# Spectral attention loop: joined VectorE operations, one reciprocal for key and value, fp32 projections, GpSimd left out

## What was changed

GpSimd does no work in the loop. VectorE takes over the sum of squares (one operation of three tiles), all complex products (two tiles to an operation where it can, with one factor broadcast) and the low part of the result (one operation). The product key times value needs only the product of the two divisors, so one reciprocal of two tiles serves key times value, and query. ScalarE takes over the normalization of the rows, adds the small constant to the magnitudes of value and query, and runs Sqrt, Ln, Exp and the high part on joined tiles. The projections are plain fp32 matmuls with unsplit weights and rows (two for each output tile where six were), and the low part of the rows is no longer made. The output product stays split, with one wait for both parts. The sign of the inverse matrix is turned. The split buffers of the later stages are allocated after this stage, and the setting of their zero columns in the stage before is gone. The semaphore declarations are left out here, and removed lines too, since they stand in the listing above; all is less indented than in the kernel.

```diff
         dve.wait_ge(s_std, 1)
         dve.reciprocal(rstd[:, :], rstd[:, :]).then_inc(s_ready, 1)
+        dve.wait_ge(s_ready, 1)
+        dve.scalar_tensor_tensor(out=offset[:, :], in0=chip.mv[:, :, 0], scalar=-1.0, in1=rstd[:, :], op0=ALU.mult, op1=ALU.mult).then_inc(s_prep, 1)
         dve.wait_ge(s_ld, 16 * 8)
         dve.tensor_copy(inv_hi[:], inv_raw[:]).then_inc(s_prep, 1)
...
+        dve.wait_ge(s_prep, 2)
         dve.tensor_tensor(inv_lo[:], inv_raw[:], inv_hi[:].bitcast(F32), ALU.subtract).then_inc(s_prep, 1)
         for n in range(3 * KT):
             w, mt = n // KT, n % KT
...
             dve.wait_ge(s_wf, n + 1)
...
+            dve.tensor_copy(w_nyq[:, mt, w:w + 1], p_j[n % 4][:, D:D + 1]).then_inc(s_prep, 1)
+            dve.tensor_copy(w_f[:, mt, w], p_j[n % 4][:, 0:D]).then_inc(s_we, 1)
         dve.memset(w_nyq[:, :, 3:4], 0.0).then_inc(s_prep, 1)
...
 xn = sb("xn", [P, BT, D])
...
+x_full = sb("x_full", [P, 2, KT, BLK])
+sq = sb("sq", [P, 3, 2, BLK])
+kq = sb("keys_queries", [P, 2, 2, 2, BLK])
+value = sb("values", [P, 2, 2, BLK])
 mag = sb("mag", [P, 3, BLK])
...
+div = sb("divisors", [P, 2, BLK])
+rec = sb("rec", [P, 2, BLK])
+m_re = sb("m_re", [P, 2, BLK])
+m_im = sb("m_im", [P, 2, BLK])
 cum = sb("cum", [P, 2, BLK])
+o = sb("o", [P, 2, BLK])
...
+        def projections(i, ns):
+            pe.wait_ge(s_xf, KT * (i + 1))
             for n in ns:
                 w, ri = ORDER[n // 2], n % 2
...
+                if 6 * i + n >= 4:
                     pe.wait_ge(s_fk, 6 * i + n - 3)
...
+                for k in range(KT):
+                    mm = pe.matmul(p_j[(6 * i + n) % 4][:, :], w_f[:, k, w, ri * P:(ri + 1) * P], x_full[:, i % 2, k], start=(k == 0), stop=(k == KT - 1))
+                mm.then_inc(s_pj, 1)
...
+        for i in range(2):
+            for kt in range(KT):
+                transposes(i, kt)
+            if i == 0:
+                nyquist(0)
+        projections(0, range(6))
+        for i in range(NB):
+            if i + 1 < NB:
+                projections(i + 1, range(4))
             nyquist_sums(i)
...
+            if i + 1 < NB:
+                projections(i + 1, (4, 5))
                 nyquist(i + 1)
...
+            if i + 2 < NB:
                 transposes(i + 2, 0)
...
+            if i:
+                outputs(i - 1)
+            if i + 2 < NB:
                 transposes(i + 2, 1)
...
         outputs(NB - 1)
...
+        def rows(i, first=False):
+            if not first:
+                act.wait_ge(s_tr, KT * i)
+            for t in range(BT):
+                tile = ds(BT * i + t, 1)
+                act.activation(xn[:, t:t + 1], chip.h[:, tile], ACT.Identity, bias=offset[:, tile], scale=rstd[:, tile]).then_inc(s_xn, 1)
+        def columns(i, kt):
             act.wait_ge(s_tr, KT * i + kt + 1)
...
             if not isinstance(i, int) or i > 1:
...
+                act.wait_ge(s_pj, 6 * (i - 1))
+                act.wait_ge(s_nq, i - 1)
+            act.activation(x_full[:, ds(i % 2, 1), kt], p_t[:, :].unsqueeze(1), ACT.Copy).then_inc(s_xf, 1)
+        def spectra(i, parity):
+            if not isinstance(i, int) or i > 0:
+                act.wait_ge(s_pow, i)
+            if not isinstance(i, int) or i > 1:
+                act.wait_ge(s_oq, 2 * (i - 1))
             for n, w in enumerate(ORDER):
...
+                dst = value if w == V else kq[:, 0 if w == K else 1]
                 for ri in range(2):
...
+                    bank = p_j[(2 * parity + 2 * n + ri) % 4]
                     act.wait_ge(s_pj, 6 * i + 2 * n + ri + 1)
...
+                    act.activation(sq[:, w, ri], bank[:, :], ACT.Square, bias=b_f[:, ri, w:w + 1]).then_inc(s_sq, 1)
+                    act.activation(dst[:, ri, parity], bank[:, :], ACT.Identity, bias=b_f[:, ri, w:w + 1]).then_inc(s_fk, 1)
         def magnitudes(i):
...
+            act.wait_ge(s_pow, i + 1)
+            act.activation(mag[:], mag[:], ACT.Sqrt).then_inc(s_mag, 1)
+            act.wait_ge(s_mag, i + 1)
+            act.activation(mag[:, V], mag[:, V], ACT.Identity, bias=eps[:, :]).then_inc(s_me, 1)
+            act.activation(div[:, 1], mag[:, Q], ACT.Identity, bias=eps[:, :]).then_inc(s_me, 1)
         def reciprocals(i):
...
+            act.wait_ge(s_d, i + 1)
+            act.wait_ge(s_me, 2 * i + 2)
+            act.activation(rec[:], div[:], ACT.Ln).then_inc(s_ln, 1)
+            act.wait_ge(s_ln, i + 1)
+            act.activation(rec[:], rec[:], ACT.Exp, scale=-1.0).then_inc(s_y0, 1)
+        def high(i, first=False):
+            act.wait_ge(s_o, 2 * (i + 1))
+            if not first:
+                act.wait_ge(s_y, BT * i)
+            act.activation(o_hi[:], o[:], ACT.Copy).then_inc(s_oh, 1)
+        def body(i, parity, ahead=2, first=False):
             if ahead >= 1:
...
+                spectra(i + 1, 1 - parity)
             if ahead >= 2:
...
+                rows(i + 2)
             if ahead >= 1:
                 magnitudes(i + 1)
             if ahead >= 2:
...
+                columns(i + 2, 0)
             if ahead >= 1:
                 reciprocals(i + 1)
...
+            if ahead >= 2:
+                columns(i + 2, 1)
+            high(i, first)
+        rows(0, first=True)
         for kt in range(KT):
...
+            columns(0, kt)
+        rows(1)
         for kt in range(KT):
...
+            columns(1, kt)
+        spectra(0, 0)
         magnitudes(0)
         reciprocals(0)
...
+        body(0, 0, first=True)
+        body(1, 1)
+        with act.Fori(1, NB // 2 - 1, 1) as n:
+            body(2 * n, 0)
...
+        def power(i):
+            dve.wait_ge(s_sq, 6 * (i + 1))
+            dve.tensor_tensor(mag[:], sq[:, :, 0], sq[:, :, 1], ALU.add).then_inc(s_pow, 1)
+        def divisors(i):
+            dve.wait_ge(s_me, 2 * i + 1)
+            dve.scalar_tensor_tensor(out=div[:, 0], in0=mag[:, K], scalar=EPS, in1=mag[:, V], op0=ALU.add, op1=ALU.mult).then_inc(s_d, 1)
+        def units(i, parity):
+            dve.wait_ge(s_y0, i + 1)
+            dve.wait_ge(s_fk, 6 * (i + 1))
+            dve.tensor_tensor(div[:], div[:], rec[:], ALU.mult).then_inc(s_r, 1)
+            dve.wait_ge(s_r, 2 * i + 1)
+            dve.scalar_tensor_tensor(out=div[:], in0=div[:], scalar=2.0, in1=rec[:], op0=ALU.subtract, op1=ALU.mult).then_inc(s_r, 1)
+            dve.wait_ge(s_r, 2 * i + 2)
+            for w in range(2):
+                f = kq[:, w, :, parity]
+                dve.tensor_tensor(f, f, div[:, w:w + 1].to_broadcast([P, 2, BLK]), ALU.mult).then_inc(s_u, 1)
+        def products(i, parity):
+            dve.wait_ge(s_u, 2 * i + 1)
+            dve.tensor_tensor(m_re[:], kq[:, 0, 0, parity].unsqueeze(1).to_broadcast([P, 2, BLK]), value[:, :, parity], ALU.mult).then_inc(s_m, 1)
+            for n, r in ((0, 1), (1, 0)):
+                dve.tensor_tensor(m_im[:, n], kq[:, 0, 1, parity], value[:, r, parity], ALU.mult).then_inc(s_m, 1)
+        def sums(i):
+            dve.wait_ge(s_m, 3 * (i + 1))
+            for r, op in ((0, ALU.subtract), (1, ALU.add)):
+                for b in range(BI):
+                    dve.tensor_tensor_scan(cum[:, r, b * S:(b + 1) * S], m_re[:, r, b * S:(b + 1) * S], m_im[:, r, b * S:(b + 1) * S],
+                                           initial=0.0, op0=ALU.add, op1=op).then_inc(s_c, 1)
+        def unbind(i, parity):
+            dve.wait_ge(s_c, 2 * BI * (i + 1))
+            dve.wait_ge(s_u, 2 * (i + 1))
+            for r, dst in ((0, m_re), (1, m_im)):
+                dve.tensor_tensor(dst[:], cum[:], kq[:, 1, r, parity].unsqueeze(1).to_broadcast([P, 2, BLK]), ALU.mult).then_inc(s_oq, 1)
+            dve.wait_ge(s_oq, 2 * (i + 1))
+            if not isinstance(i, int) or i > 0:
+                dve.wait_ge(s_ol, i)
+            for r, op in ((0, ALU.add), (1, ALU.subtract)):
+                dve.tensor_tensor(o[:, r], m_re[:, r], m_im[:, 1 - r], op).then_inc(s_o, 1)
+        def low(i):
+            dve.wait_ge(s_oh, i + 1)
+            dve.tensor_tensor(o_lo[:], o[:], o_hi[:].bitcast(F32), ALU.subtract).then_inc(s_ol, 1)
...
+        def residual(i):
             dve.wait_ge(s_z, i + 1)
             for t in range(BT):
                 h = chip.h[:, ds(BT * i + t, 1)]
                 dve.scalar_tensor_tensor(out=h, in0=alt_row[:, :].unsqueeze(1), scalar=nyq_z[:, t:t + 1], in1=h, op0=ALU.mult, op1=ALU.add).then_inc(s_hz, 1)
...
+        def results(i):
+            dve.wait_ge(s_hz, BT * (i + 1))
+            for t in range(0, BT, 2):
+                h = chip.h[:, ds(BT * i + t, 2)]
+                dve.wait_ge(s_y, BT * i + t + 2)
+                dve.tensor_tensor(h, h, p_o[:, t:t + 2], ALU.add).then_inc(s_h, 1)
+            dve.wait_ge(s_h, 2 * (i + 1))
+            stats.block(dve, chip.h, chip.mv, i)
+        def body(i, parity, first=False, last=False):
+            nyquist(i)
+            units(i, parity)
+            if not first:
+                low(i - 1)
+            products(i, parity)
```

(194 more changed lines are left out.)

80 lines of the change are left out of this document (12 added, 68 removed).

## The program it belongs to

```python
def unit_projection(x):
    f = jnp.fft.fft(x)
    f = f / (jnp.abs(f) + EPS)          # EPS = 1e-8
    return jnp.fft.ifft(f).real
query = unit_projection(jnp.einsum('bsd,ed->bse', x, Wq) + bq)   # x = layernorm(h)
keys = unit_projection(jnp.einsum('bsd,ed->bse', x, Wk) + bk)
values = unit_projection(jnp.einsum('bsd,ed->bse', x, Wv) + bv)
x_k = bind(keys, values)                # ifft(fft(k) * fft(v)).real
s = jnp.cumsum(x_k, axis=1)
out = unbind(s, query)                  # ifft(fft(s) * conj(fft(q))).real
```

## Baseline

| what | value |
|---|---|
| median of three runs | 2341.29 us |
| the profiled execution's own time | 2341.36 us |
| its span in the profile | 2339.5 us |
| TensorE busy | 1688.8 us (72%) |
| VectorE busy | 1810.2 us (77%) |
| ScalarE busy | 1054.1 us (45%) |
| GpSimd busy | 738.3 us (32%) |
| mean granted TensorE clock | 0.881 of full |

### Its profile

The page is one execution under the profiler, slowest core; times in us unless marked ns, Lnnn a source line. Parts: engine busy times, 40 slices in busy tenths (PEclk is TensorE's granted clock), DMA queues, the critical chain, the costliest instruction groups (busy, mean ns, idle before and its releaser), DMA issues. The chain is left out here.

```text
span 2339.5 us, 29966 instructions
## 1 busy us (share of the span) xinstructions
PE 1688.8 (72%) x8740; PEld 1430.4 (61%) x8740; DVE 1810.2 (77%) x3233; ACT 1054.1 (45%) x1673; POOL 738.3 (32%) x535
## 2 busy tenths in 40 slices
PE   0056674618999699999999999446657189993876
PEld 0045553617888588888888888335546178783665
DVE  8938999545776588888888888479999567776887
ACT  0027664313333355555555555235555455542554
POOL 0304444006400223333333333224344133331554
PEclk9986776558999799999999999668778599996999
DMA  4220000210200444444455444400000100001001
GB/s 128 109 83 1 0 0 0 76 39 10 29 18 18 149 113 123 129 124 122 125 130 130 128 124 95 98 11 0 0 0 0 41 1 0 0 0 37 19 18 37
DMA packets 88125, 132.48 MB, mean 57 GB/s; under 512 B 26225, under 2 KB 67697, under 8 KB 86913
## 3 DMA queue, kind: packets, MB, share of 16 engines
q1 hardware_dynamic: 68352, 107.57, 14.9%
q0 software_dynamic: 19712, 24.20, 5.9%
HBM read 101.78 MB, written 30.04 MB: 56 GB/s over the span
## 5 line engine op out<-in xcount | busy, mean ns | idle before, releaser
L100 PE MATMUL p_r<-xs_hi,w_hi_r 128*128 128x512 f32 x736 | 295.6, 402 | 28.2 <-DVE g_r L1181 25.2
L102 PE MATMUL p_r<-xs_hi,w_lo_r 128*128 128x512 f32 x736 | 291.8, 396 | 0.0
L101 PE MATMUL p_r<-xs_lo,w_hi_r 128*128 128x512 f32 x736 | 291.4, 396 | 0.0
L1397 POOL DMA_INDIRECT h_acc<-y_out,slot_token x92 | 145.1, 1577 | 436.4 <-ACT y_out L1462 415.4
L100 PEld LDWEIGHTS p_r<-xs_hi,w_hi_r 128*128 128x128 f32 x736 | 139.5, 189 | 61.4 <-DVE g_r L1181 28.0
L1389 POOL DMA_INDIRECT x_in<-token_rows,slot_token x92 | 114.2, 1241 | 180.1 <-POOLq L1204 150.1
L102 PEld LDWEIGHTS p_r<-xs_hi,w_lo_r 128*128 128x128 f32 x736 | 139.2, 189 | 32.5
L101 PEld LDWEIGHTS p_r<-xs_lo,w_hi_r 128*128 128x128 f32 x736 | 139.6, 190 | 28.7
L1157 ACT ACTIVATE lin_r<-p_r,b 128x512 f32<-128x512 f32 x184 | 124.4, 676 | 46.4 <-PE p_r L102 41.6
L1166 ACT ACTIVATE sg_r<-g_r 128x512 f32<-128x512 f32 x92 | 58.2, 633 | 182.5 <-DVE g_r L1183 182.5
L100 PE MATMUL p_s<-x_hi,w_hi_s 128*128 (+1 forms) x256 | 103.0, 402 | 42.3 <-PEq L1216 42.3
(11 more groups left out here) (407 smaller groups left out, 5643.0 us busy)
## 6 DMA issues: line engine op xcount, KB each, us to landing
w_raw<-in_w SPq DMA_DIRECT2D x115, 512.0 KB, 3.6
h<-in_x SPq DMA_DIRECT2D x4, 1024.0 KB, 8.0
h_rows<-h SPq DMA_DIRECT2D x4, 1024.0 KB, 3.9
h<-h_rows SPq DMA_DIRECT2D x4, 1024.0 KB, 5.3
token_rows<-xn_rows SPq DMA_DIRECT2D x8, 512.0 KB, 3.0
h_acc<-h SPq DMA_DIRECT2D x8, 512.0 KB, 2.9
h<-h_acc SPq DMA_DIRECT2D x8, 512.0 KB, 8.8
out_h<-h SPq DMA_DIRECT2D x8, 512.0 KB, 2.9
```

Source lines behind the costliest of these rows:

```text
L100: pe.matmul(out, w_hi, m_hi, start=(first and k == 0), stop=False)
L101: pe.matmul(out, w_hi, m_lo, start=False, stop=False)
L102: mm = pe.matmul(out, w_lo, m_hi, start=False, stop=(last and k == n - 1))
L1397: pool.indirect_dma_start(scratch["h_acc"], bass.IndirectOffsetOnAxis(ap=route.token[:, BT * n + t, 0:1], axis=0), y_out[:, n % 2, t], Non ...
```

## Timing with the edit

The kernel after takes 2317.96 us (median of four runs, 2317.52 to 2319.54) against 2341.28 us before: a ratio of 0.99, 95% interval 0.9883 to 0.9917, or 23.3 us less. The profiled execution took 2317.52 us, with a span of 2315.7 us. The forecast was 2292 us, with 2276 to 2312 as its range.

What follows compares the result with a forecast made beforehand. VectorE was taken to bound the attention loop, its block falling from 31.25 to 24.7 us; 39 us over six full blocks, about 8 over the last two and about 3 from setup and start made 50, so 2292 us, range 2276 to 2312.

Steps and rivals of the forecast that it cites:

- 6.5 were forecast: Attention loop: VectorE's block falls from a pitch of 31.25 us to 24.7, so 6.5 us less a block.
- VectorE bounds the loop before, and much of its time is contention: Attention loop before: VectorE busy 56.36 of 60 us, pitch 31.25 us, operations stretched (0.69 us alone, 1.327 mean) with GpSimd working.
- the joined operations would make VectorE's block 24.7 us: VectorE's new block: units 15.6 us, scans 2.5, residual operations 1.6, Nyquist chain, statistics and waits some 5; sum 24.7.
- The Nyquist chain, statistics and waits: Term of VectorE's new block: Nyquist chain, statistics and chained waits take some 5 us.
- the 26 units of 512 elements: Term of VectorE's new block: 26 units, each 0.68 us less about 0.08 of overlap, take 15.6 us.
- both fit: ScalarE and TensorE in the loop: 21 us a block each, under VectorE's 24.7, not by much.
- 39 and most of 8 were forecast: Attention loop: 39 us less over six full blocks, about 8 less over the last two, which carry less.
- fp32 products would cost little (13 us a block): TensorE in the loop: twelve fp32 products of 512 columns at about 1.1 us each take 13 us.
- the clock might stay at half: TensorE in the loop: products take 21 us, TensorE 33 a block, kernel about 2355 us; chance of slower 0.05.
- setup and start would give 3 us: Before the loop: setup without split weights and the shorter start give about 3 us.

## Afterwards

### Why the prediction came out wrong

The main cause of the measured outcome: the change shortened VectorE's block as forecast, from 31.25 us to 23.2 of work, but the loop now turns in 27.3 us, because TensorE and ScalarE wait for each other in a ring that VectorE isn't part of. With one ScalarE copy moved ahead of Ln and Exp, and nothing else changed, the kernel took 2293.24 us instead of 2317.96, with a pitch of 23.3 us. The change itself had moved that copy behind them.

That this kernel lands beside the forecast of 2292 us is partly luck: its blocks took 8.0 us less than before, where 6.5 were forecast, and its first refinement came 3.2 us later than before (183.06 against 179.86), where the start was to give 3.

**That VectorE bounds the loop before, and much of its time is contention: right.** Without GpSimd the residual operation fell from 974 to 475 ns and the scan from 843 to 672. With GpSimd put to work on a private tile beside the new loop, joined operations rose from 1.22 to 2.29 us, four scans from 2.43 to 6.64, and the kernel took 2365.28 us, more than before the change. The Trainium skill, "GPSIMD Engine Reference", section "Specifications", says that the two engines share their interfaces to SBUF, and that VectorE instructions with two SBUF inputs are affected; these numbers agree.

**That the joined operations would make VectorE's block 24.7 us: right, a little high.** It measured 23.2 by the timeline of the kernel after and 23.3 as a pitch once the ring was out of the way. The Nyquist chain, statistics and waits were taken as 5 us and measured 3.7; the 26 units of 512 elements were taken as 15.6 and measured 15.5. Joining and the single reciprocal seem hardly to have made VectorE's block shorter by themselves. In the kernel before, the excess over undisturbed durations in a block is 3 x (1.327 - 0.69) for the second Newton operation, 3 x (1.02 - 0.69) for the first, 2 x (1.239 - 0.68) for the products, 4 x (0.974 - 0.475) for the residual and 4 x (0.843 - 0.672) for the scans, 6.7 us. Taken off 31.25 that leaves 24.5, some 1.0 of it waits (0.63, 0.23 and 0.17), close to the 23.2 that the new block works. By this count the joining paid for the work taken over from GpSimd, and the gain on VectorE is the contention that went. That share is an argument from durations; only the cost of GpSimd's presence was run.

**That the others "both fit" under VectorE's block: wrong, and this is the step that failed.** The prediction added up ScalarE's work (21 us) and TensorE's (21 us) and compared each sum with 24.7. The sums were near: in 120 us of the kernel after, ScalarE was busy 90.06 us, or 20.5 a block, and TensorE 88.41, 20.1. But the two don't overlap freely. The projections of the next block need both halves of its rows, ScalarE copies the second half behind Ln and Exp, and ScalarE's next large task is to evict those very projections. TensorE waited 4.57 us for the copy, ScalarE 2.93 us for the first product and 0.45 to 1.55 for each of the others; the turn adds up to 27.3 us. In the kernel before, ScalarE copied the second half ahead of Ln and Exp; the diff moves it behind them, beside all that it says of joining, and the prediction read past it. TensorE started late before too:

```profile
263.35 0.79 PE L100 MATMUL p_j<-x_hi,wf_hi 128*128 x1 [8.01 <-DVE x_lo L707]
```

That start was released by VectorE's low part of the rows, and VectorE was busy 56.36 of 60 us, so the order of ScalarE's copies didn't set the pitch there; no run varied it in the kernel before. Of the forecast of 6.5 us a block 3.9 came true: 24.9 us up to the last block, where 39 and most of 8 were forecast.

**That fp32 products would cost little (13 us a block): right as a sum, wrong on the path.** They measured 13.7 us a block (10.03 for four output tiles and 3.68 for two). At full clock the products of two output tiles take 3.68 us in fp32 and 3.04 as six fp32r matmuls each. That is small against TensorE's spare time, but it stands in the ring at full length. With six fp32r matmuls in place of two of fp32 (the low parts left out of the values), the pitch fell from 27.3 to 24.0 us and the kernel took 2296.8 us.

**That the clock might stay at half: it didn't, but it took part.** The mean granted clock rose from 0.78 to 0.89 of full in the same stretch. Yet after each idle time of 4.57 us the products began at half clock, 1.2 GHz: the first two records took 2.08 us, and four products 10.03 us, against 7.13 after an idle time of 0.69 us, in which the clock stayed at 2.4 GHz. So the slow clock adds 2.9 us to each turn of the ring, and the copy moved ahead took that out of the products too. The Trainium skill, "TensorE: Matmul & The Clock Gate", section "Part 1: The HAM clock gate", says that the idle array falls to 1.2 GHz and that activity releases it; these rows agree.

**That setup and start would give 3 us: wrong, they cost 2.8.** VectorE's first refinement came at 182.62 us instead of 179.86. The copies of the setup did get fewer, and the first eviction came at 163.51 instead of 164.77. But the first block's last eviction came at 173.01 instead of 172.39, as ScalarE now waits 0.45 us for most of the fp32 products and the evictions follow one another at 1.72 us instead of 1.41. And behind it nothing runs beside the joined operations: the sum of squares of all three spectra (1.76 us), Sqrt (1.48) and the two additions (1.3) stand one after another, and refinement waits for Exp of both tiles (1.06 us). Before, Sqrt began at 172.96, at once behind the last eviction, and the first refinement needed Exp of one tile.

**What VectorE's spare time was worth.** With the residual reduced to 4 columns VectorE worked 1.05 us less a block and the pitch stayed at 27.25 us; the kernel took 2314.0 us, with what it gained outside the steady blocks. So VectorE's wait of 3.7 us is slack.

### What to carry to other kernels

When a change takes the fullest engine down, adding up the others' busy time isn't enough: follow one turn of the loop through the waits in the program order of each engine, and add up what stands one behind the other. A copy that another engine needs next belongs ahead of work whose result is needed later; here that order was worth 24.7 us and cost no instruction. Before joining operations to save time on VectorE, see which of its durations are stretched while GpSimd is at work: here one operation took 0.69 us alone and 1.64 beside it.

### What the runs showed of the hardware that was not expected

- Short operations suffer most from GpSimd: four scans of 128x256 took 6.64 us beside it, against 2.43 alone, a factor of 2.7, and two multiplications of 128x512 took 3.42 against 1.29; one of 128x1024 went from 1.22 to 2.29. In the kernel before, four scans took 2.43 us where no GpSimd operation ran beside them (at 401.96) and 3.46 where one did for 1.6 us (at 376.40).
- The slowing is mutual: in one block of the kernel before, GpSimd's addition of two 128x512 tiles took 1.71 us (at 281.58) beside a VectorE operation stretched to 1.64, and 1.28 at 285.36. The nine chained multiplications took 17.58 us, 1.95 each, with single ones of 1.53 to 2.68.
- A table load of 1.28 us stands before Ln and another before Exp in each block of the kernel before and of the kernel after, though Exp follows Ln at once. The Trainium skill, "ScalarE: Activation LUTs", section "Table sets: the hidden batching unit", says that one set holds both functions, so that one load would do; this trace shows two, and no run here tried one.
- An fp32 matmul with 512 columns shows as two records, which at full clock follow one another at 0.44 to 0.46 us (16 in 7.13 us, 8 in 3.68), so 0.9 us for the matmul.
